# Attention outputs with the values stationary: P normalised before its transpose, ScalarE taking the result out

### Which function is being tuned?

```python
# x: (4, 512, 128).  A small full attention gives s; the stack below gives g; out = x + s * silu(g).
for i in range(6):                                     # DEPTH
    x = attn_layer(shift_tokens(x), ...) + x
    x = ffn_layer(shift_tokens(x), ...) + x

def attn_layer(x, Wqkv, qs, ksc, Wo):                  # 16 heads of 64
    q, k, v = split(x @ Wqkv)
    q, k = l2norm(q) * qs, l2norm(k) * ksc             # then rotary, scaled
    out = local_attention(q, k, v)
    return out @ Wo

def local_attention(q, k, v):                          # window of 32
    # queries of window w see the keys of windows w-1 ("front") and w ("own")
    sim = einsum('bhwie,bhwje->bhwij', bq, bk2) * 8.0  # 32 x 64 for a head and window
    attn = softmax(where(mask, -inf, sim))
    return einsum('bhwij,bhwje->bhwie', attn, bv2)

def ffn_layer(x, ...):                                 # 128 -> 2 x 341 -> 128
    a, gate = split(layernorm(x) @ W1 + b1)
    return a * gelu(gate) @ W2 + b2
```

### What was edited?

The outputs swap their operands. Before, P turned (32 keys x 32 queries) was stationary and 64 columns of V moved, so one matmul served one window, one key half and one row group, and the result had queries on the partitions; VectorE transposed it out of PSUM, and GpSimd multiplied it by the reciprocal sums laid out in rows. Now V (32 keys x 64 channels) is stationary and P turned moves, over the two windows of queries that see this block of keys; channels come out on the partitions, row groups 0 and 1 in PSUM bank 4 and 2 and 3 in bank 5. ScalarE copies both banks out in one activation an item. P is normalised by GpSimd before VectorE turns it, group by group, by a reciprocal taken group by group; the transposes of the outputs and those of the reciprocals are gone. The scores of an item wait for this one copy of the item before. Wo is laid out differently, by eight DMAs a layer in place of one. The order lists are changed with it.

```diff
--- before.py
+++ after.py
@@ -58,22 +58,22 @@
 
 
 ORDER = dict(
-    PE=("O0a O0b Ka Kb O1a Qa Qb O1b S0 Ya S1 Yb C Z Va A Vb Na Nb",
+    PE=("O0a O0b Ka Kb O1a O1b Qa Qb S0 Ya S1 Yb C Z Va A Vb Na Nb",
         "O0a O0b U O1a O1b H0 H1 H2 S0 S1 D Qa Qb Ka Kb Va Vb Na Nb",
         "O0a O0b Ka Kb O1a O1b Qa Qb Z S0 S1 Ya Yb C Va A Vb Na Nb",
         "O0a O0b U O1a O1b H0 H1 H2 S0 S1 D Qa Qb Ka Kb Va Vb Na Nb"),
     ACT=("E1 ce sk Z L v r",
-         "G g0 g1 g2 X E0 q sq k sk E1 v r k+ q+ sq+ E0+ E1+",
+         "G T g0 g1 g2 X E0 q sq k sk E1 v r k+ T+ q+ sq+ E0+ E1+",
          "ce sk L v r",
-         "G g0 g1 g2 X Z E0 q sq k sk E1 v r k+ q+ sq+ E0+"),
-    DVE=("T0 T1 w0 cq w1 hq y hk ck t0 t1 s s d d d d n n T0+ u n n n n",
-         "T1 G0 G1 G2 w0 z w1 cq hq t0 hk ck t1 s n n s n n n n",
-         "T0 T1 w0 cq w1 hq y hk ck t0 t1 s s d d d d n n T0+ u n n n n",
-         "T1 G0 G1 G2 w0 w1 z cq hq t0 hk ck t1 s n n s n n n n"),
-    POOL=("n0 uq n1 uk jq jk n0+ W",
-          "uq uk jq n1 jk W n0+",
-          "uq n1 uk jk jq W n0+",
-          "uq uk jq jk W n1"))
+         "G T g0 g1 g2 X Z E0 q sq k sk E1 v r k+ T+ q+ sq+ E0+"),
+    DVE=("w0 cq w1 r0 hq y r1 hk ck t0 t1 d d d d n n u n n n n",
+         "G0 G1 G2 w0 z w1 cq hq r0 hk ck n n r1 t0 n t1 n n n",
+         "w0 cq w1 r0 hq y r1 hk ck t0 t1 d d d d n n u n n n n",
+         "G0 G1 G2 w0 w1 z cq hq r0 hk ck n n r1 t0 n t1 n n n"),
+    POOL=("uq m0 uk m1 jq jk W",
+          "uq uk jq m0 jk m1 W",
+          "uq m0 uk m1 jk jq W",
+          "uq uk jq m0 jk m1 W"))
 
 
 def windows(part):
@@ -134,7 +134,6 @@
         qE, kE, uq, uk, sqq, sqk = (temps[:, n].rearrange("p (k t) -> p k t", k=GP) for n in range(6))
         P, Pt = [temps[:, 6 + n] for n in range(2)], [temps[:, 8 + n] for n in range(2)]
         oT = sb("oT", [128, 2, 2, 2 * MAXT])
-        rd_row = sb("rd_row", [128, 2, 2, MAXW, 32])
         ss_t = sb("ss_t", [128, MAXW, 32])
         rn = sb("rn", [128, 2, 4, MAXW])
         root_a, root_t = sb("root_a", [128, 4 * MAXW]), sb("root_t", [128, 4 * MAXW])
@@ -205,9 +204,9 @@
         q_mm, k_mm, v_mm, q_ev, k_ev, v_ev = (sem(n) for n in ("q_mm", "k_mm", "v_mm", "q_ev", "k_ev", "v_ev"))
         sq_ok, cos_ok, u_ok, sh_ok, r_ok = (sems(n) for n in ("sq_ok", "cos_ok", "u_ok", "sh_ok", "r_ok"))
         ss_mm, ss_tr, rs, rk_ok = (sem(n) for n in ("ss_mm", "ss_tr", "rs", "rk_ok"))
-        s_mm, w_ok, x_ok, low_ok, e_ok, ps_ok, d_ok, pt_ok = (
-            sem(n) for n in ("s_mm", "w_ok", "x_ok", "low_ok", "e_ok", "ps_ok", "d_ok", "pt_ok"))
-        o_mm, o_ev, on_ok, rr_ok, y_mm, y_add = (sem(n) for n in ("o_mm", "o_ev", "on_ok", "rr_ok", "y_mm", "y_add"))
+        s_mm, w_ok, x_ok, low_ok, e_ok, d_ok, p_ok, pt_ok = (
+            sem(n) for n in ("s_mm", "w_ok", "x_ok", "low_ok", "e_ok", "d_ok", "p_ok", "pt_ok"))
+        o_mm, o_ev, y_mm, y_add = (sem(n) for n in ("o_mm", "o_ev", "y_mm", "y_add"))
         c_mm, c_sq, var_mm, var_ln, var_ex, vr, xn_ok, hb_mm, hb_ok = (
             sem(n) for n in ("c_mm", "c_sq", "var_mm", "var_ln", "var_ex", "vr", "xn_ok", "hb_mm", "hb_ok"))
         ss_ln, ss_ex, mean_ok = (sem(n) for n in ("ss_ln", "ss_ex", "mean_ok"))
@@ -288,7 +287,11 @@
                     projections(layer)
                 if layer >= 2:
                     sp.wait_ge(y_mm, 2 * layer - 2)
-                sp.dma_start(wo_sb[:, k], wo[PAIRS * layer:PAIRS * layer + PAIRS].rearrange("k p c -> p k c")).then_inc(ld_wo[k], 16)
+                for r in range(4):
+                    for pp in range(2):
+                        q = 2 * pp + r // 2
+                        sp.dma_start(wo_sb[32 * r:32 * r + 32, k, pp:PAIRS:2],
+                                     wo[PAIRS * layer + r % 2:PAIRS * layer + PAIRS:2, 32 * q:32 * q + 32].rearrange("k p c -> p k c")).then_inc(ld_wo[k], 16)
                 if layer >= 2:
                     sp.wait_ge(z_mm, 2 * layer - 2)
                 sp.dma_start(w1_sb[:, k], w1[layer]).then_inc(ld_w[k], 16)
@@ -416,7 +419,7 @@
 
             def scores(i, p):
                 part, g, par, ka, qa, e = place(i)
-                need(pe, o_ev, 2 * i - 1 + p)
+                need(pe, o_ev, i)
                 r = slice(32 * p, 32 * p + 32)
                 mm(bank(4 + p)[:, 0:64 * (e - qa)], ident4[r, :], mask_sb[r, 64 * qa:64 * e])
                 for t in range(2):
@@ -433,21 +436,20 @@
                 o.then_inc(s_mm, 1)
 
             def outputs(i, p, second):
+
                 part, g, par, ka, qa, e = place(i)
                 if p == 0:
                     pe.wait_ge(v_ev, i + 1)
                 pe.wait_ge(pt_ok, 2 * i + p + 1)
                 nq = e - qa
-                out2 = bank(4 + p)[:, 0:64 * nq].rearrange("p (h t) -> p h t", h=2)
-                for w in halves(qa, e, second):
-                    front = not (w == ka and part % 2 == 0)
-                    for half in range(0 if front else 1, 2):
-                        c = 64 * (nq * p + w - qa) + 32 * half
-                        for q in range(4):
-                            r = slice(32 * q, 32 * q + 32)
-                            o = mm(out2[r, :, W * (w - qa):W * (w - qa) + W], Pt[par][r, c:c + 32],
-                                   V[g][r, w - 1 + half, 64 * p:64 * p + 64].rearrange("p (h c) -> p h c", h=2),
-                                   start=half == 0 or not front, stop=half == 1)
+                first = qa if qa == ka and part % 2 == 0 else qa - 1
+                for u in halves(first, e, second):
+                    a, b = max(u, qa), min(u + 2, e)
+                    c = 64 * (nq * p + a - qa) + (32 if a == u else 0)
+                    for q in range(4):
+                        r, m, k = slice(32 * q, 32 * q + 32), 64 * (q % 2), MAXT * p
+                        o = mm(bank(4 + q // 2)[m:m + 64, k + W * (a - qa):k + W * (b - qa)], V[g][r, u, 64 * p:64 * p + 64],
+                               Pt[par][r, c:c + 32 * (b - a)], start=p == 0 and u == first, stop=True, skip_group_check=True)
                 if second:
                     o.then_inc(o_mm, 1)
 
@@ -455,13 +457,13 @@
                 _, qa, e = windows(part)
                 n, layer = (e - qa) * W, part // 2
                 if part % 2 == 0:
-                    pe.wait_ge(ld_wo[layer % 2], 16 * (layer // 2) + 16)
+                    pe.wait_ge(ld_wo[layer % 2], 128 * (layer // 2) + 128)
                 need(pe, h_ok[2], part)
                 if part == 0:
                     pe.wait_ge(a_out, 1)
                 for k in range(4 * half, 4 * half + 4):
                     if k % 2 == 0:
-                        pe.wait_ge(on_ok, 4 * part + k // 2 + 1)
+                        pe.wait_ge(o_ev, 2 * part + k // 4 + 1)
                     o = mm(bF[0][:, 0:n], wo_sb[:, layer % 2, k, :], oT[:, k // 4, k // 2 % 2, n * (k % 2):n * (k % 2) + n],
                            start=k == 0, stop=k == PAIRS - 1)
                 if half:
@@ -707,12 +709,20 @@
                 _, _, par, _, qa, e = place(i)
                 nq = e - qa
                 act.wait_ge(low_ok, 2 * i + p + 1)
-                need(act, d_ok, i - 1)
+                need(act, d_ok, 2 * i - 3 + p)
                 for w in range(nq):
                     seg = P[par][:, 64 * (nq * p + w):64 * (nq * p + w) + 64]
                     n = act.activation(seg, seg, ACT.Exp, bias=low[:, par, p, w:w + 1], scale=-1.0,
                                        accum_out=psums[:, par, p, w:w + 1])
                 n.then_inc(e_ok, 1)
+
+            def turned(i):
+                part, g, _, _, qa, e = place(i)
+                n = (e - qa) * W
+                act.wait_ge(o_mm, 2 * i + 2)
+                need(act, y_mm, part)
+                copy(oT[:, g, :, 0:2 * n].rearrange("p h (k t) -> p h k t", k=2),
+                     bS.rearrange("p (k h t) -> p h k t", k=2, h=2)[:, :, :, 0:n]).then_inc(o_ev, 1)
 
             def result(i):
                 if i == 0:
@@ -767,7 +777,7 @@
                                bias=hbias[0:m, part // 2 % 2, 1, j:j + 1]).then_inc(g_ok[j], 1)
 
             steps = dict(q=(project, 1, 0), sq=(squares, 1, 0), k=(project, 1, 1), sk=(squares, 1, 1), v=(value, 1),
-                         E0=(exps, 0, 0), E1=(exps, 0, 1), r=(roots, 1), Z=(result, 0))
+                         E0=(exps, 0, 0), E1=(exps, 0, 1), T=(turned, -1), r=(roots, 1), Z=(result, 0))
             begin = dict(ce=(centred,), L=(deviations,))
             end = dict(G=(gelu_table,), X=(exp_table_again,), g0=(gelu, 0), g1=(gelu, 1), g2=(gelu, 2))
 
@@ -961,32 +971,19 @@
                 v.wait_ge(x_ok, 2 * i + p + 1)
                 v.tensor_reduce(low[:, par, p, 0:nq], mine, AX.X, ALU.min).then_inc(low_ok, 1)
 
+            def inverse_sum(i, p):
+                _, _, par, _, qa, e = place(i)
+                nq = e - qa
+                v.wait_ge(e_ok, 2 * i + p + 1)
+                need(v, p_ok, 2 * i - 3 + p)
```

(43 more changed lines are left out.)

### Where does the old version spend its time?

How to read it: one execution, slowest core, us unless ns; L and a number is a source line. 1 busy time by engine, 2 the same in 40 slices (tenths; PEclk the granted TensorE clock), 3 DMA queues, 4 the chain that set the end, 5 groups by cost and what they waited for, 6 DMA issues and landing times.

```text
span 546.7 us, 20750 instructions; the slowest of 8 cores (531.8 to 546.7 us)
## 1 busy us (share of the span) xinstructions
PE 424.4 (78%) x8841; PEld 320.8 (59%) x8841; DVE 370.3 (68%) x870; ACT 275.9 (50%) x825; POOL 274.7 (50%) x183
## 2 busy tenths in 40 slices
PE   3645989778787887877877878877888788977964
PEld 1411336566566576666666767656666666755753
DVE  5649654768547857857957778586585776757742
ACT  3400566365355555645664555744646356464533
POOL 6441014567407818617747547385372744647510
PEclk9966699789789799899998999998899879998986
DMA  8760006000300110120110301103011000000000
GB/s 176 173 171 4 2 2 194 2 4 1 119 2 2 41 41 4 29 91 4 41 41 2 118 5 41 41 3 117 1 43 41 3 1 4 4 2 2 4 2 11
DMA packets 19446, 21.71 MB, mean 40 GB/s; under 512 B 1333, under 2 KB 18020, under 8 KB 19236
## 3 DMA queue, kind: packets, MB, share of 16 engines
q1 hardware_dynamic: 19248, 19.74, 12.8%
q10 hardware_dynamic: 108, 0.66, 0.7%
HBM read 18.67 MB, written 0.52 MB: 35 GB/s over the span
## 4 chain that ended last, share of the span: by engine, by line
issue 34%; PE 22%; DVE 19%; POOL 18%; DMA 4%; ACT 2%; SPq 0%; DVEq 0%; POOLq 0%; ACTq 0%
PE PS L342 21%; POOL temps L1194 9%; DVE kr L920 4%; POOL oT L1222 3%; DVE temps L929 3%; DVE qr L920 3%; POOL kr L1203 2%; POOL qr L1203 2%; DVE mx L1148 2%; POOL weights L1213 1%; DMA kst<-kst 1%; DMA kst<-oT 1%; DVE temps L959 1%; DVE temps L969 1%; DVE xf L1004 1%
## 5 line engine op out<-in xcount | busy, mean ns | idle before, releaser
L1194 POOL TENSOR_TENSOR temps<-temps,rot_sb 128x768 f32<-128x768 f32 (+5 forms) x48 | 93.4, 1957 | 96.9 <-ACT temps L690 96.9
L713 ACT ACTIVATE temps<-temps,low 128x64 f32<-128x64 f32 x256 | 86.1, 341 | 33.9 <-DVE low L962 33.8
L342 PE MATMUL PS<-xa,slab 128*128 128x192 f32 (+5 forms) x384 | 74.5, 345 | 35.6 <-DVE ss_t L936 20.7
L342 PEld LDWEIGHTS PS<-xa,slab 128*128 128x128 f32 x384 | 63.1, 199 | 44.1 <-DVE ss_t L936 22.5
L342 PE MATMUL PS<-V,temps 32*32 32x64 f32 x4064 | 71.9, 224 | 11.3 <-DVE temps L969 5.5
L342 PEld LDWEIGHTS PS<-V,temps 32*32 32x32 f32 x4064 | 64.0, 111 | 22.6 <-issue 19.5
L1222 POOL TENSOR_TENSOR oT<-oT,rd_row 128x384 f32<-128x384 f32 (+4 forms) x48 | 54.8, 1146 | 24.4 <-DVE oT L989 24.4
L690 ACT ACTIVATE temps<-PS,par_all 128x768 f32<-128x768 f32 (+5 forms) x48 | 42.0, 875 | 48.6 <-PE PS L342 48.3
L1213 POOL TENSOR_TENSOR weights<-rk_row,rn 128x768 f32<-128x768 f32 (+4 forms) x24 | 31.9, 1331 | 56.9 <-DVE rk_row L948 56.9
L1203 POOL TENSOR_TENSOR kr<-kr,temps 128x768 f32<-128x768 f32 (+5 forms) x24 | 41.9, 1744 | 33.3 <-DVE kr L920 26.0
L342 PE MATMUL PS<-slab,xa 128*32 128x128 f32 x1104 | 44.5, 310 | 7.2 <-ACT temps L698 7.2
(11 more groups left out here) (123 smaller groups left out, 721.8 us busy)
## 6 DMA issues: line engine op xcount, KB each, us to landing
slab<-qkv SPq DMA_DIRECT2D x6, 1536.0 KB, 8.8
wo_sb<-wo SPq DMA_DIRECT2D x6, 512.0 KB, 4.2
w_sb<-w SPq DMA_DIRECT2D x6, 341.0 KB
rot_sb<-rot SPq DMA_DIRECT2D x1, 896.0 KB, 13.0
kst<-kst SPq DMA_DIRECT2D x2, 384.0 KB
w_sb<-w SPq DMA_DIRECT2D x6, 128.0 KB
slab<-scr_q ACTq DMA_DIRECT2D x3, 216.0 KB
kst<-oT SPq DMA_DIRECT2D x3, 128.0 KB
```

Of the source, the lines that this page charges most:

```text
L342: return pe.matmul(o, l, r, start=start, stop=stop, **k)
L713: n = act.activation(seg, seg, ACT.Exp, bias=low[:, par, p, w:w + 1], scale=-1.0, accum_out=psums[:, par, p, w:w + 1])
L1194: pool.tensor_tensor((uq, uk)[t][:, :, 0:n], (qE, kE)[t][:, :, 0:n], rot_sb[:, 2 * t + 1:2 * t + 2, W * ka:W * e].broadcast_to([128, GP, n ...
```

### How fast was the old version?

| | before |
| --- | --- |
| median of 3 runs | 549.92 us |
| the profiled execution | 548.5 us |
| its slowest core, span | 546.7 us |
| TensorE busy (matmul) | 424.4 us, 78% |
| VectorE busy | 370.3 us, 68% |
| ScalarE busy | 275.9 us, 50% |
| GpSimd busy | 274.7 us, 50% |

### What was predicted before the run?

No engine alone was taken to set the pace, but handovers between four engines in a fixed order. With four matmuls at a time the terms summed to about +0.2 us a part, 2 us in all: 552 us, 80% range 534 to 573.

### What happened to the run time?

Slower: a run takes 5.7% more time than it did.

The changed kernel takes 580.0 us (578.41 to 580.87), against 548.73 us for the kernel before beside it. The ratio is 1.057, 95% interval 1.051 to 1.063: some 31 us slower, and outside the range given. Times are medians over all runs, slow ones among them, while ratios compare fast runs alone. The profiled execution took 578.41 us, its slowest core 576.0 us.

The account below looks back on a forecast made before the run.

Parts of the forecast that it names:

- the first group's outputs: On TensorE, formerly in free time, now waiting for join, multiplication and transpose; keys and queries 0.8 to 1.5 us later.
- shorter outputs: Output matmuls on TensorE, if running four at a time, give back 0.5 to 1 us a part.
- the wait of the product with Wo: On the path, the product with Wo no longer waits for the late multiplication: 0.5 us a part saved.
- its place: The product with Wo no longer stands behind the late multiplication: up to 1 us in all saved a part.
- the shift: On TensorE, the first group's outputs run where the keys ran; keys and queries 0.8 to 1.5 us later a part.
- two at a time: New output matmuls on TensorE run in pairs: nothing gained on outputs, +1.5 to 2 us a part, some 570 us.
- four at a time: New output matmuls on TensorE: six windows fall from 1.5 to about 0.95 us a group; 60% chance; 552 us.
- the case of 570 us: Whole kernel, if the new matmuls run only two at a time: +1.5 to 2 us a part.
- The multiplication: On GpSimd, 1.15 us each, moved from behind the outputs to before them at the same size.
- GpSimd's second sine product: The second rotary product on GpSimd stands behind the exps and a multiplication, about 1 us late a part.
- The transposes: VectorE's transposes of the outputs, 24.6 us in 48 pieces, and those of the reciprocals, are removed.
- the copy ahead of the gelus: ScalarE's added copy, about 0.9 us each, stands before the gelus and costs up to 0.6 us a part.

### Why was the prediction wrong?

**The main cause.** The change costs 31 us because the part's second item, in 12 parts, has the first head group of P normalised and turned late: the lists put GpSimd's multiplication by the reciprocal sums behind the join of the queries (the sum of the rotary's two halves) and VectorE's transpose behind two norm steps. TensorE works in order and stands still for it, 54.8 us in all where it stood 5.5 us, and behind a wait of 4.1 us it runs at half its clock (granted clock 0.50, keys 2.50 us where they took 1.35). With only places in the lists changed (reciprocal, multiplication and transpose of the first group earlier, the second group's multiplication before the keys' join), the kernel took 550.6 us, 0.999 (0.993 to 1.005) of the kernel before. With the operands swapped and P turned as it is, the multiplication behind the outputs as before (its factors in the wrong layout, so that the work is the same and the values are not), it took 0.986; with P normalised first in those places and the old operands, 1.082.

**Right: where the wait would arise.** The prediction said that the first group's outputs, which had run in time that TensorE had free, would wait for a join, a multiplication and a transpose, and run where the keys ran. The trace shows that chain.

**Wrong: the size of that term, 0.8 to 1.5 us a part.** It priced a shift of work that keeps its speed. In the stage it looked at, counted from the end of the norms, the keys start 5.74 us behind it and not 3.51, and the queries 9.60 us and not 5.60: they come 2.2 and 4.0 us later. With matmuls on constants filling the wait, P turned no earlier but the clock at 1.00, they come 1.5 and 1.6 us later, about the upper end of what was said. The first scores, which also have the gain of the shorter outputs, came 3.21 us later in the changed kernel and 0.85 us later with the filler. The 2.4 us between are the lower clock: keys 2.50 us and not 1.35, six-window outputs 1.72 and 1.50 us and not 1.02. Nothing in the sum stood for it, though the trace before had the sign: in one part the keys took 2.87 us, at a clock of 0.52, behind a wait of 2.77 us, where keys of the same size took 1.57 us in others. Over the kernel that filler took the ratio from 1.057 to 1.014, so three quarters of the cost come back when the clock is held up; when the wait goes, all of it does. The Trainium skill, "TensorE: Matmul & The Clock Gate", section "What's actually happening", says that the throttled state is the default and activity releases it; this trace agrees, with 0.50 behind 4.1 us of idle time and 1.00 again at 336 to 339 us, after some 5 us of work without a wait.

**Wrong beside it: how the terms were added.** The sum had, a part, 0.5 us off for the wait of the product with Wo, up to 1 off for its place, 0.8 to 1.5 on for the shift, about 1 on for GpSimd, up to 0.6 on for the copy, and 0.5 to 1 off for shorter outputs. That is -0.7 to +2.1 us with its middle at 0.7, some 558 us, and not +0.2. Taking the shorter outputs away adds 0.5 to 1 us, so matmuls running two at a time would have given 0.7 to 1.2 us a part, not 1.5 to 2. Even the highest sum, about 575 us, lies below the 580 us measured: the lower clock had no term in it.

**Right, and not enough: four at a time.** The prediction gave 60% to the new matmuls running four at a time. They come close to it: at a clock of 1.00, 56 records took 1.02 us, 18 ns each, and 80 took 1.37 us, 17 ns each; the forecast for a group of six windows was 0.95 us with four at a time and 1.5 us with two. The Trainium skill, "TensorEngine Tiling (Array Packing)", section "Available Configurations", lists 32 rows by 64 columns as eight independent tiles. The kernel uses four of them, and the 17 ns agree with four at work together. But the prediction tied the case of 570 us to two at a time, and 552 us to four. The faster matmul came and the kernel was at 580 us: the branch that decided was not the one that was weighed.

**Right in size: the small terms.** The wait of the product with Wo for the late multiplication, 6.5 us in all, is gone; the prediction gave it 0.5 us a part. The multiplication was put at its old size and is smaller, 0.91 us on average and not 1.15. GpSimd's second sine product starts 3.85 us behind the first and not 3.05, 0.8 us late where about 1 was said. The transposes were off the path: dropping them gave VectorE 31 us of busy time back, and the run with the swapped operands and the multiplication left behind the outputs, which has them gone too, is only 1.4% faster than the kernel before.

**No cost that shows: the eight loads of Wo and ScalarE's copy as such.** Both stand in the run that took 0.999 (first group normalised early) and in the one that took 0.986 (multiplication behind the outputs). Neither was taken out by itself.

**Right in size, but not alone: the copy ahead of the gelus, up to 0.6 us.** The wait before the hidden layer's last matmul in one part is 2.12 us where it was 0.81, and these waits sum to 16.3 us where they were 8.0. In that part the first gelu starts 2.64 us behind the start of the hidden layer's first matmuls, where it was 1.20 us. The copy holds it up by 0.5 us (table load ended at 350.61 us, gelu at 351.12). The other 0.95 us is the table load itself, which starts 0.85 us behind those matmuls and not 0.10 us ahead of them, as the roots of the norms before it on ScalarE waited 2.44 us for VectorE (1.61 before). The prediction had nothing for that. It is not the main cause: with the first group early these waits are still 15.4 us, and the time is that of the kernel before.

**The chances.** Slower was the likeliest of the three outcomes at 38%, and it came, but through a cost that the sum did not have. The range up to 573 us left out that a wait costs time a second time, through the clock behind it.

### What carries over to other kernels?

When a step moves ahead of a consumer on an engine that works in order, find its producer's idle time and put it there: here GpSimd stood idle for 8.3 us ahead of the rotary's sine products in the changed kernel, and using that time was worth 5.8 points. Price a new TensorE wait with the work behind it at the lower clock, not only with its own length, where the trace shows such drops behind waits of that length. A faster matmul form is worth testing apart from what it forces on others: here the swap, with the transposes out of PSUM gone and without the early normalising, was worth 1.4%.

### What did the runs show of the hardware?

- The granted clock fell within a wait of 4.1 us (mean 0.81 over it) and stayed at 0.50 for the next 4.1 us of work. Waits of 2.0 us were followed by it at times too: with the first group early the keys took 2.40 us at 0.53 behind 2.03 us of idle time, over which the clock still stood at 1.00, while in the kernel before they took 1.35 us at 1.00 behind 1.48 us:

```profile
319.40:321.80 2.40, 2.40 (x12) 2.07 (x14) 1.95 (x5) 0.45 (x2) 2.06 (x2) 0.53 0.00 0
```

- More work for TensorE did not always raise the clock, and two cores can have one of their own. With 7 more matmuls a part in the kernel before, core 6, the slowest, had these stretches; the kernel before without them had 1.00 on all eight cores from 300 to 330 us:

```profile
300.00:314.00 14.00, 10.23 (x256) 8.25 (x255) 9.60 (x29) 6.43 (x21) 7.55 (x5) 0.76 0.36 115
314.00:330.00 16.00, 14.08 (x209) 11.62 (x209) 7.47 (x16) 9.00 (x31) 3.67 (x3) 0.72 0.01 3
331.80:334.00 2.20, 2.20 (x23) 2.14 (x16) 2.17 (x6) 0.00 (x0) 1.55 (x1) 0.81 0.01 4
334.00:340.00 6.00, 6.00 (x148) 5.12 (x147) 3.03 (x10) 2.63 (x5) 4.16 (x4) 0.81 0.01 3
```

  In the last two rows TensorE is busy all the time at 0.81, neither of its two levels. Core 7 had 0.81 there too, and the other six had 1.00; from 300 to 314 us all eight were at 0.69 to 0.88. The Trainium skill, "TensorE: Matmul & The Clock Gate", section "Seeing it yourself", tells of a peak-current limit that takes a whole die to 13/16, which is 0.81. The value agrees; that it takes the whole die does not, as cores 4 and 5 of the same die stood at 1.00. What brought it on was not tried. Nor is it why this kernel is slower than the one before: three more executions took 557.1 to 559.7 us with no core's mean clock under 0.90. On that chip the kernel before has cores with a mean clock of 0.86 to 0.89 too, two or more at a time, in seven of 13 executions; these took 550.3 to 555.5 us where the other six took 545.7 to 547.5 us.
- GpSimd's multiplication of 128x384 took 0.83 us with the first group early and 1.41 us in the changed kernel, there beside VectorE's cosine product (327.62 to 329.00 us). That they get in each other's way is read from these rows alone.
